# Near products in a step of their own for the first chunk, and earlier places for their move and for the sums

**Trace summary.** One profiled execution on the slowest core, in us unless ns is written; L12 is line 12 of the kernel. 1 busy time (PEld: TensorE's weight loads), 2 busy tenths in 40 slices (PEclk: granted clock), 3 DMA queues, 4 the chain that ended last, 5 costly groups with the idle time before them and its releaser, 6 DMA issues.

```text
span 476.4 us, 10424 instructions
## 1 busy us (share of the span) xinstructions
PE 404.4 (85%) x4156; PEld 386.3 (81%) x4156; DVE 278.6 (58%) x548; ACT 140.5 (29%) x350; POOL 230.2 (48%) x238
## 2 busy tenths in 40 slices
PE   0842996889869997899969996999799996989987
PEld 0732986779869997899959996999799996989986
DVE  1758994489826772578545882677257845473120
ACT  3140024322213324333403521332433341242321
POOL 6777777777777773777177726775000000000000
PEclk9957698789879999899989998999989998999999
DMA  5946891897045631664055604562164305630000
GB/s 163 253 100 172 226 230 48 211 243 168 8 112 146 170 85 34 187 160 126 3 145 165 193 8 108 151 171 81 40 181 127 107 6 149 184 114 13 3 0 2
DMA packets 45418, 57.07 MB, mean 120 GB/s; under 512 B 9758, under 2 KB 23129, under 8 KB 45114
## 3 DMA queue, kind: packets, MB, share of 16 engines
q1 hardware_dynamic: 37076, 53.19, 39.0%
q0 software_dynamic: 7488, 1.93, 3.8%
q10 hardware_dynamic: 806, 1.28, 1.0%
HBM read 13.70 MB, written 0.00 MB: 29 GB/s over the span
## 4 chain that ended last, share of the span: by engine, by line
PE 69%; issue 9%; DMA 6%; DVE 5%; SPq 5%; POOL 4%; ACT 1%; ACTq 0%; DVEq 0%
PE acc L753 32%; PE top_ps L813 13%; PE wide L796 5%; POOL rows_sb L391 4%; DMA b_sb<-s_sb 4%; PE wide L730 3%; SPq L286 3%; PE top_ps L837 3%; PE wide L772 2%; PE xg_ps L813 2%; PE wide L879 2%; PE top_ps L827 2%; DVE z_sb L513 2%; PE xg_ps L783 2%; DMA a_sb<-s_sb 1%
## 5 line engine op out<-in xcount | busy, mean ns | idle before, releaser
L391 POOL DMA_INDIRECT rows_sb<-in_tbl,ids_sb x234 | 230.0, 983 | 100.2 <-issue 70.1
L753 PE MATMUL acc<-w_sb,z_sb 128*128 128x128 f32 x1536 | 214.7, 292 | 39.5 <-issue 30.7
L753 PEld LDWEIGHTS acc<-w_sb,z_sb 128*128 128x128 f32 x1536 | 198.8, 206 | 44.1 <-issue 42.3
L651 ACT COPY g_sb<-wide 128x320 f32<-128x320 f32 x124 | 89.7, 730 | 232.7 <-PE wide L796 232.7
L513 DVE TENSOR_TENSOR z_sb<-b_sb,a_sb 117x512 f32<-117x512 f32 x192 | 122.7, 688 | 5.4 <-DMA a_sb<-s_sb 3.6
L813 PE MATMUL top_ps<-g_sb,w_sb 128*128 128x128 f32 x546 | 73.6, 280 | 1.6 <-ACT y_sb L671 1.6
L813 PEld LDWEIGHTS top_ps<-g_sb,w_sb 128*128 128x128 f32 x546 | 66.8, 194 | 2.9 <-ACT y_sb L671 1.8
L481 DVE TENSOR_TENSOR near_sb<-s_sb,a_sb 78x512 f32<-78x512 f32 x32 | 22.1, 691 | 73.6 <-DMA z_sb<-near_sb 71.6
L642 ACT COPY left_sb<-wide 128x128 f32<-128x128 f32 x128 | 41.4, 326 | 18.5 <-PE wide L772 18.5
L796 PE MATMUL wide<-xd_sb,x1g_sb 32*128 32x80 f32 x1024 | 35.7, 278 | 4.2 <-DVE x1g_sb L499 4.2
L796 PEld LDWEIGHTS wide<-xd_sb,x1g_sb 32*128 32x128 f32 x1024 | 33.8, 198 | 5.2 <-DVE x1g_sb L499 4.9
(11 more groups left out here) (88 smaller groups left out, 260.6 us busy)
## 6 DMA issues: line engine op xcount, KB each, us to landing
b_sb<-s_sb SPq DMA_DIRECT2D x95, 234.0 KB
a_sb<-s_sb SPq DMA_DIRECT2D x179, 78.0 KB
z_sb<-near_sb SPq DMA_DIRECT2D x32, 132.0 KB
rows_sb<-in_tbl,ids_sb POOLq DMA_INDIRECT x234, 4.9
small_ids_sb<-in_small_ids SPq DMA_DIRECT2D x2, 1152.0 KB, 7.5
hot_ids_sb<-in_hot_ids SPq DMA_DIRECT2D x5, 384.0 KB
w_sb<-in_w SPq DMA_DIRECT2D x2, 640.0 KB
wt_sb<-in_wt SPq DMA_DIRECT2D x2, 512.0 KB, 5.0
```

The costliest lines, as they stand in the source:

```text
L391: nc.gpsimd.indirect_dma_start(rows_sb[:, u, f * DIM:(f + 1) * DIM], None, tables[f], bass.IndirectOffsetOnAxis(ap=ids_sb[:, t, f:f + 1], ...
L651: nc.scalar.copy(kept_samples(c - 1)[:, r], summed(r)).then_inc(g_ready, 1)
L753: last = nc.tensor.matmul(acc[c % 2][:, g * OUT:(g + 1) * OUT], z_sb[:, slot, g * 128:(g + 1) * 128], w0_sb[:, s, :], start=(s == 0 and g ...
```

**Old kernel.**

| | before |
|---|---|
| time, median of 3 (lowest to highest) | 477.39 us (473.45 to 478.39) |
| profiled execution, its own time | 478.29 us |
| its span, which the profile divides up | 476.4 us |
| TensorE matmuls busy | 404.4 us (85%) |
| VectorE busy | 278.6 us (58%) |
| GpSimd busy | 230.2 us (48%) |
| ScalarE busy | 140.5 us (29%) |
| mean granted TensorE clock | 0.931 |

**Reference program.**

```python
e = stack([tbl_f[ids[:, f]] for f in range(39)], axis=1)      # [1024, 39, 16]
# _cin(e, [W0, W1]), all float32
X0 = Xi = e
for W in weights:                                             # W0 [39*39, 128], W1 [39*128, 128]
    z = einsum('bmd,bnd->bdmn', X0, Xi).reshape(B, 16, -1)
    Xi = einsum('bdp,po->bod', z, W)
    res.append(Xi)
z = sum(concatenate(res, axis=1), axis=-1)                    # [1024, 256]
h = maximum(concatenate([z, dense_ctx], axis=1) @ W_top1 + b_top1, 0)
h = maximum(h @ W_top2 + b_top2, 0)
y = h @ W_top3
```

**Patch.**

- SyncE issues the move of the last chunk's near products (`load_extra`) ahead of the wait for the next tile's rows and ahead of the loads of the chunk, where it stood behind three of these loads.
- VectorE runs `keep_x1g` ahead of the near products of the chunk, where it stood behind them and the squares. In the first chunk the squares go behind the second product.
- The first chunk's near products are not moved. TensorE takes them in a step of four matmuls of 78 rows straight from `near_sb` (`first_near`), with a slab of weights of its own, and the six steps of this chunk have 117 rows in place of 128. The weight tiles `w0_sb` and `w0_other` are one slab larger (three lines, left out below with the new semaphore).

```diff
...
@@ -329,22 +330,20 @@
             def chunk(t, q):
 
                 c = CHUNKS * t + q
+                if c > 1:
+                    load_extra(c - 1)
                 if q == 0:
                     sp.wait_ge(s_ready, 4 * (t + 1))
                 wait(sp, z_ready, STEPS * (c - 1))
                 for j in range(len(TURNS)):
                     if c or j == 2:
                         load_turned(sp, t, q, 0, j)
-                if c > 1:
-                    load_extra(c - 1)
                 for shift in SHIFTS[1:]:
                     if c or shift != FIRST_BY_ACT:
                         load_shifted(sp, t, q, shift)
                 for j in range(len(TURNS)):
                     if c >= CHUNKS or c == j == 0:
                         load_turned(sp, t, q, 1, j)
-                if c == 0:
-                    load_extra(0)
 
             def load_extra(c):
 
@@ -476,8 +475,10 @@
 
                 c = CHUNKS * t + q
                 dve.wait_ge(a_in[q % 2][0], 16 * len(TURNS) * (c // 2 + 1))
-                if c:
-                    dve.wait_ge(extra_in[(c - 1) % 2], 16 * ((c - 1) // 2 + 1))
+                if c == 1:
+                    dve.wait_ge(first_near_done, 1)
+                elif c:
+                    dve.wait_ge(extra_in[(c - 1) % 2], 16 * (c // 2))
                 nc.vector.tensor_tensor(near_sb[:, :], rows_of_x(t, q, 0, NEAR), a_sb[0:NEAR, q % 2, 0, :], ALU.mult
                                         ).then_inc(near_ready, 1)
 
@@ -533,12 +534,15 @@
             def chunk(t, q):
 
                 c = CHUNKS * t + q
-                near_products(t, q)
-                squares(t, q)
                 if c >= 2:
                     keep_x1g(c - 2)
+                near_products(t, q)
+                if c:
+                    squares(t, q)
                 for s in range(STEPS):
                     product(t, q, s)
+                    if c == 0 and s == 1:
+                        squares(t, q)
                     if s == DIAGONAL_AT and q % 2:
                         diagonals(c - 1)
                     if (q, s) == ADD_AT and t >= 2:
@@ -740,19 +744,29 @@
                     pe.wait_ge(left_ready, PARTS * (CHUNKS * (t - 1) + 2) + n + 1)
                     turn_rows(t, n)
 
+            def first_near():
+
+                pe.wait_ge(near_ready, 1)
+                pe.wait_ge(block_masked, banks + next_banks.index(acc[0]) + 1)
+                for g in range(GROUPS):
+                    last = nc.tensor.matmul(acc[0][:, g * OUT:(g + 1) * OUT], near_sb[:, g * 128:(g + 1) * 128],
+                                            w0_sb[0:NEAR, STEPS + 1, :], start=(g == 0), stop=False)
+                last.then_inc(first_near_done, 1)
+
             def weigh(c, s):
 
                 pe.wait_ge(z_ready, STEPS * c + s + 1)
                 if s == 0:
-                    pe.wait_ge(extra_in[c % 2], 16 * (c // 2 + 1))
+                    wait(pe, extra_in[c % 2], 16 * ((c + 1) // 2))
                     wait(pe, x1g_ready, c - 1)
-                    if c < 2:
+                    if c == 1:
                         pe.wait_ge(block_masked, banks + next_banks.index(acc[c]) + 1)
                 slot = c % 2 * STEPS + s
+                rows = slice(0, 128 if c else STACK)
                 for g in range(GROUPS):
                     last = nc.tensor.matmul(acc[c % 2][:, g * OUT:(g + 1) * OUT],
-                                            z_sb[:, slot, g * 128:(g + 1) * 128], w0_sb[:, s, :],
-                                            start=(s == 0 and g == 0),
+                                            z_sb[rows, slot, g * 128:(g + 1) * 128], w0_sb[rows, s, :],
+                                            start=(c > 0 and s == 0 and g == 0),
                                             stop=(s == STEPS - 1 and g == GROUPS - 1))
                 last.then_inc(w0_done, 1)
 
@@ -937,6 +951,7 @@
                 pick_blocks(1, k, next_banks[k])
             pe.wait_ge(w0_folded, 1)
             pe.wait_ge(mask_set, 2 * GROUPS)
+            first_near()
             for t, q in every_chunk:
                 chunk(t, q)
 
@@ -1004,6 +1019,12 @@
         pairs += near[LEFT + k::STEPS]
     none = np.zeros(OUT, np.float32)
     left = np.concatenate([w0[m[:LEFT], m[:LEFT]], np.zeros((PART - LEFT, OUT), np.float32)])
+    first_near, first_near_nm = np.zeros((2, 128, OUT), np.float32)
+    for k in range(LEFT, NEAR):
+        a, b = near[k]
+        first_near[k] = w0[a, b]
+        if a != b:
+            first_near_nm[k] = w0[b, a]
     wt1 = np.asarray(inputs["W_top1"])
     spare = PART - CTX - 1
     ctx_t = np.concatenate([np.asarray(inputs["dense_ctx"]).T, np.ones((1, BATCH), np.float32),
@@ -1015,8 +1036,8 @@
         "in_ids": ids,
         "in_small_ids": ids[:2 * TILE, :small].reshape(2, TILE, small).transpose(0, 2, 1).reshape(2, -1),
         "in_hot_ids": ids[2 * TILE:, :HOT].reshape(TILES - 2, TILE, HOT).transpose(0, 2, 1).reshape(TILES - 2, -1),
-        "in_w0_mn": np.concatenate([np.stack([w0[a, b] for a, b in pairs])] + [left] * GROUPS),
-        "in_w0_nm": np.concatenate([np.stack([w0[b, a] if a != b else none for a, b in pairs]), np.zeros((128, OUT), np.float32)]),
+        "in_w0_mn": np.concatenate([np.stack([w0[a, b] for a, b in pairs])] + [left] * GROUPS + [first_near]),
+        "in_w0_nm": np.concatenate([np.stack([w0[b, a] if a != b else none for a, b in pairs]), np.zeros((128, OUT), np.float32), first_near_nm]),
         "in_w1": np.asarray(inputs["L0_rec_W1"]).reshape(FIELDS, OUT, OUT)[order].reshape(FIELDS * OUT, OUT),
         "in_wt1": wt1[:2 * OUT], "in_wt1_rest": wt1_rest.reshape(PART, PARTS, OUT).transpose(1, 0, 2).reshape(-1, OUT),
         "in_wt2": np.asarray(inputs["W_top2"]), "in_bt2": np.asarray(inputs["b_top2"]).reshape(-1, 128).T,
```

More of the change, by code:

```diff
@@ L116, in sem @@
             return ctx.enter_context(nc.semaphore(name))
-        w0_sb = sbuf("w0_sb", [128, STEPS + 1, OUT])
+        w0_sb = sbuf("w0_sb", [128, STEPS + 2, OUT])
         w1_sb = sbuf("w1_sb", [OUT, FIELDS, OUT])
@@ L171, in build @@
             early_hot = early_sbuf("early_hot", [128, small * TILE])
-            w0_other = early_sbuf("w0_other", [128, STEPS + 1, OUT])
+            w0_other = early_sbuf("w0_other", [128, STEPS + 2, OUT])
         b_sb = sbuf("b_sb", [STACK, 2, len(SHIFTS) - 1, COLS])
@@ L223, in build @@
         near_ready = sem("near_ready")
+        first_near_done = sem("first_near_done")
         extra_in = [sem("extra_in_even"), sem("extra_in_odd")]
```

**Predicted.** From the second tile on TensorE was taken to bound the kernel, apart from six boundary waits. The terms summed to 477.4 - 36 - 3 - 2 + 2 = 438 us, with a range of 430 to 450 us.

**After the run.** Faster: a run takes 8.4% less time than it did.

The changed kernel takes 436.49 us (median of 3, 435.56 to 437.66) against 477.39 us before; the ratio is 0.9164, with a 95% interval of 0.9076 to 0.9252. The profiled execution has a span of 433.5 us against 476.4 us.

A forecast was written before the change was run, and what follows sets the result against it.

The forecast's parts named there:

- The holes at the boundaries: Six tile boundaries, TensorE before the products: moving near products ahead of the tile's wait saves 6 x (4.3 + 1.2 + 0.5) = 36 us.
- The slower clock behind each wait: TensorE after each boundary wait: 16 matmuls take 3.18 us instead of 1.95, and small matmuls behind lose some 0.5 us.
- VectorE's sums first let the pair sums find them ready: VectorE's sums go first, so TensorE's pair sums, now reached sooner, find them ready; no size given.
- The boundary into the second tile: The same hole before 84.88 us, where loads are dense: 3 of its 6 us counted as gain.
- The first chunk without its move: First chunk: TensorE could start at 43.8 us instead of 47.36, products still end near 52.8; 2 us gain counted.
- New small waits: Near products following TensorE's end of a chunk, and the chain of loads, near products and move, may take 1 or 2 us back.

**Why the prediction was right, and where its steps missed.**

The main cause of the 40.9 us: before the change, at each of the six tile boundaries from the second tile's end on, TensorE stood 4.3 us (the hole) because the near products of a tile's last chunk were moved only 14 us after they were made, when SyncE had seen the next tile's rows and issued three loads of them; and it came back on the slower clock. Two changes of order were needed to remove this, SyncE's and VectorE's: with the first alone the kernel took 467.0 us (459.84 to 474.55), with the second alone 475.12, with both 436.03, against 475.59 before.

- **The holes at the boundaries, 6 x 6.0 = 36 us.** Right. The third to the seventh tile each became 6.1 us shorter, and in the second tile the stretch from the hole to the next turn went from 18.63 to 12.07 us, 6.6 us; together 37 us. The chain of cause was right as well: with the move put back behind the wait for the tile, but ahead of the three loads, 450.08 us were measured, with six waits of 1.8 to 2.3 us. The rest of the 4.3 us, some 2.4 us, goes with the three loads that stood ahead of the move.
- **The slower clock behind each wait, 1.7 us of these 6.0.** Right. At the boundary near 190 us, from the products' start to the next tile's turn, TensorE took 13.72 us before (192.08 to 205.80) and takes 12.08 us after (175.34 to 187.42) for the same matmuls. In the windows view the granted clock was 1.00 ahead of the hole (180.0 to 187.8 us) and 0.59 behind it (192.08 to 195.70). At the boundary before it was 0.50 for the whole of 140.13 to 144.00 us, and 16 matmuls took 3.75 us there and 1.95 at full speed. The two levels are 1.2 and 2.4 GHz, the ones that the Trainium skill states (TensorE: Matmul & The Clock Gate, What's actually happening); the trace agrees, with granted clocks of 0.50 and 1.00.
- **VectorE's sums first let the pair sums find them ready.** Right, and worth more than the prediction said, which gave it no number. With SyncE's order alone the wait moved 2.4 us on, to the pair sums, which waited 2.4 us for the sums and then ran slowly as well (in the slowest of four executions, the one profiled); most of the gain was lost. Moving only the 1.2 us of squares from ahead of the sums to behind them brought the time from 467.0 to 449.2 us.
- **The boundary into the second tile, 3 us.** Missed: up to the second tile's turn the changed kernel gained 0.45 us, this boundary and the first chunk together. The hole before 84.88 us is gone, but one of 6.12 us stands before 93.71 us, in front of the next chunk. TensorE came to this chunk at 87.59 us, 8.8 us after the loads of the tile's rows had begun (at the boundary near 175 us, 12.9 us after). Its move was issued at 86.64 us, behind nine loads of rows and one of weights, and landed 7 us later, where the moves at later boundaries took 3.8 us before the change:

```profile
86.01 0.53 SPq L359 DMA_DIRECT2D w_sb<-in_w  x1
86.64 0.83 SPq L353 DMA_DIRECT2D z_sb<-near_sb  x1
...
93.71 2.05 PE L767 MATMUL acc<-w_sb,z_sb 128*128 128x128 f32 x8 [6.12 <-issue]
```

  That is from the timeline of the changed kernel. With 3.8 us it would by this estimate still have come 2.9 us late. The DMA engines were 87% busy from 87.5 to 96 us; that their load delayed the move fits, but was not tried by itself. With both orders and the first chunk as before, the same hole was 5.46 us, but TensorE was at the second tile's turn at 92.27 us, 3.87 us ahead of the kernel before. So in that profile the boundary did bring its 3 us, and with the separate first step they are lost: the loads of the second tile's rows began at 76.01 us without it and at 78.76 us with it.
- **The first chunk without its move, 2 us.** Missed: in time it is worth nothing that can be measured. With both orders and the first chunk as before the kernel took 436.03 us, with the separate first step 436.49. TensorE did start earlier, by the timeline of the changed kernel:

```profile
41.91 1.37 PE L752 MATMUL acc<-w_sb,near_sb 78*128 78x128 f32 x8 [3.14 <-DVE near_sb L482]
...
43.08 1.91 PE L767 MATMUL acc<-w_sb,z_sb 117*128 117x128 f32 x8
...
45.08 0.69 DVE L514 TENSOR_TENSOR z_sb<-b_sb,a_sb 117x512 f32<-117x512 f32 x1 [2.83 <-DMA b_sb<-s_sb]
45.69 1.22 DVE L492 TENSOR_TENSOR squares_sb<-s_sb 32x128 f32<-32x128 f32 x4
...
51.33 0.69 DVE L482 TENSOR_TENSOR near_sb<-s_sb,a_sb 78x512 f32<-78x512 f32 x1
```

  The second product waits 2.83 us for its rows, and the squares, which filled this time before, now stand behind it. VectorE comes to the second chunk's near products at 51.33 us, where it was at 49.68 before. TensorE's lead of 4.4 us at its first turn is 0.45 us at the second tile's, and the loads of the second tile begin at 78.76 us against 78.63 before the change. The prediction also took the products that end near 52.8 us for the first chunk's; they are the second chunk's.
- **New small waits, 2 us the other way.** None came in the third to the seventh tile, where TensorE is busy without a gap.
- **What the prediction left out, 5.3 us.** Ahead of its hole the second tile was slowed before the change by two waits of the pair sums for the sums, 1.75 and 1.46 us, and by the slow clock behind them (behind the second, eight matmuls in 2.08 us and not 1.16); the changed kernel has neither wait. The 5.3 us are the difference of the two tiles' times up to the hole.

Outside the six boundaries the prediction had 3 + 2 - 2 = 3 us; the spans show 0.45 up to the second tile's turn and 5.3 in the second tile. That the total still came out at 436.49 us against 438 is luck in this part: some 4.5 us that did not come were made up by 5.3 us that no term held. (The profiled executions lie 42.9 us apart, the medians 40.9.)

**What to carry to other kernels.**

Where a queue issues in program order, look at what stands behind each of its waits: a transfer whose data is long ready, behind a wait for something else, costs the reader the rest of that wait; here 4.3 us a tile. Before such a wait is removed, ask which wait is next on the same engine, for a change of one order alone may be worth little (2 to 3% and nothing measurable here) where both together are worth 8.2%. And count a gap of TensorE with what comes behind it: 1.6 us more were lost on the slower clock for 4.3 us of standing still, and with the move alone put first 1.8 to 3.5 us for waits of 2.4 to 3.2 us.

**What the runs showed of the hardware that was not expected.**

The slower clock does not follow a short wait reliably. In the profile of the kernel with SyncE's order alone, taken of its slowest execution, all six boundaries from the second tile's end on had waits of 2.36 to 4.04 us and slow matmuls behind them (ten in 2.27 to 2.50 us against 1.38); but a wait of 2.45 us at 104.75 us, inside the second tile, had none (16 in 2.02 us). With the move behind the wait for the tile two of seven boundaries had them (after 2.06 and 2.08 us of waiting, but not after 2.29). With SyncE's order and the sums moved only ahead of the squares there were slow matmuls after two of the five waits of 1.1 us. In that kernel a tile took 46.6 or 46.8 us where the clock stayed and 48.2 us where it fell after the same wait. The spread of the times fits this: 445.41 to 452.12 us for this kernel, and 459.84 to 474.55 us with SyncE's order alone, against 435.56 to 437.66 us where the waits are gone. What decides it between equal waits stays open.

The other fact is one that the prediction had used. A wait of SyncE's queue holds back transfers that have nothing to do with it: the moves, whose near products began at 173.56 us before and 162.28 us after, were issued 14.7 and 0.7 us later, for their place in the queue. That a semaphore wait of a DMA is served by the sequencer that issues it, before dispatch, and not by the DMA engines, is what the Trainium skill states (DMA: Bandwidth & Descriptors, Anatomy of one DMA — SWDGE (gpsimd) path); the traces agree with it for SyncE's queue, by these two times.
